# Five engine orders of an attention and expert kernel laid anew, with x's tiles and the first key piece loaded first

## The diff under test

All five lists of units are rewritten, with the same units in other places and some of them in other banks. In the prologue SP issues the four tiles of x and the first key piece ahead of the context; the last big weight (W2, SW3) is scaled and subtracted after the conversion of the next batch's context (CN) where it came before it; six more row maxima of batch 0 stay in the prologue's list on DVE. In ATTEND0 three half or whole key projections come before the second score unit, in ATTEND one key projection before the first. In LAST some values steps and denominators stand next to each other, and the first expert output left over from batch 2 (W2_1') moves from behind the output projection to the middle of the attention. The matmuls that keep TensorE busy before the first transposes write another bank. No computation is added or removed.

```diff
@@ -78,6 +78,7 @@
     LN_STEPS = 8
     BUSY_BEFORE = (8, 6, 5, 5)
     BETWEEN_TILES = 3
+    BUSY_BANK = 4
 
     with ExitStack() as st:
         def sb(name, shape, dt):
@@ -304,105 +305,105 @@
 
         PROLOGUE = {
             "PE": (
-                "XT0@6 XT1@0 XT2@5 XT3@2 K0h@4 K0 Q0h@7 Q0 Q1h@6 B@4 B@2 B@0 Q1 K1h@7 B@2 B@4 K1 Q2h@0 B@2 B@4 "
-                "K2h@1 K2 B@2 B@4 Q2 B@2 Q3h@7 B@4 K3h@6 B@2 K3 B@4 B@0 Q3 B@4 V0h@3 B@0 V0 B@0 V1h@5 B@0 B@2 V1 "
-                "B@0 V2h@6 B@2 B@0 B@4 V2 V3h@7 B@0 B@2 MT0@6 V3 B@4 B@0 BO0@6 "),
+                "XT0@2 XT1@0 XT2@3 XT3@5 K0h@6 K0 Q0h@3 Q0 Q1h@2 B@6 B@0 B@4 K1h@3 K1 B@0 B@6 Q1 K2h@5 B@6 B@0 "
+                "K2 Q2h@4 B@0 Q2 B@0 B@2 K3h@7 K3 B@2 B@0 V0h@6 B@4 B@2 V0 V1h@0 V1 B@2 B@4 B@6 Q3h@1 Q3 B@4 B@2 "
+                "V2h@0 V2 B@4 B@2 B@6 V3h@1 V3 B@4 MT0@3 B@6 B@2 BO0@0 B@2 B@4 B@6 "),
             "ACT": (
-                "CT0 CT1 CT2 XT0 CT3 SK0 XT1 SQ0 XT2 SK1 XT3 SQ1 K0 SK2 Q0 SQ2 SK3 Q1 SQ3 K1 SH0 SW0 SH1 Q2 K2 "
-                "SH2 Q3 SW1 K3 SM0 V0 V1 SW2 SH3 V2 SW3 MT0 CN0 CN1 CN2 V3 CN3 "),
+                "CT0 CT1 XT0 CT2 SK0 CT3 XT1 XT2 SQ0 XT3 SK1 SQ1 K0 SK2 Q0 SQ2 SK3 K1 SH0 Q1 SQ3 SW0 K2 Q2 K3 "
+                "SH1 SW1 V0 SH2 SW2 V1 Q3 SH3 V2 SM0 CN0 MT0 CN1 CN2 V3 CN3 SW3 "),
             "DVE": (
-                "CT0 ST MO IV NM0 NM1 CT1 NM2 NM3 SK0 XT0 XT1 XT2 SQ0 XT3 SB K0 Q0 B B B B B K1 B B Q1 B B B Q2 "
-                "K2 B B B B B B K3 B Q3 B B B SM0 "),
+                "ST MO IV NM0 NM1 CT0 CT1 NM2 SK0 NM3 XT0 SQ0 XT1 SB XT2 XT3 K0 Q0 B B B B B K1 B B Q1 B K2 B B "
+                "Q2 B B B K3 B B B B B B Q3 B B NG0 SM0 B B B B BO0 B B B B B "),
             "POOL": (
-                "IV CT2 CT3 SK1 SQ1 SK2 SQ2 SK3 SQ3 SW0 SW1 SW2 SW3 CN0 CN1 "),
+                "IV CT2 CT3 SK1 SQ1 SK2 SQ2 SK3 SQ3 SW0 SW1 SW2 CN0 CN1 CN2 CN3 SW3 "),
             "SP": (
-                "FC0 FX0 FX1 FX2 FX3 FC1 FI FK0 FK1 FC2 FC3 FB0 FQ0 FQ1 FK2 FB1 FH FE FK3 FQ2 FW_0 FV FQ3 FW_1 "
-                "FL FO FG FW_2 QS0 FW_3 "),
+                "FX0 FX1 FX2 FX3 FK0 FC0 FC1 FI FB0 FC2 FC3 FQ0 FB1 FQ1 FK1 FL FK2 FV FK3 FQ2 FQ3 FW_0 FE FH FG "
+                "FW_1 FW_2 FW_3 FO "),
         }
...
         ATTEND0 = {
             "PE": (
-                "S B'@0 S B'@2 S B'@0 S P0 B'@4 B'@6 P1 K0h@1 S K0 S S K1h@0 S S K1 S S P2 P3 S S P4 MT1'@1 DEN0 "
-                "S S K2h@1 S S K2 S XT0@0 P5 P6 P7 XT1@0 K3h@1 S S K3 S S P8 P9 S XT2@1 XT3@0 S S P10 DEN1 P11 S "
-                "Q0h@1 Q0 S S Q1h@0 S Q1 S P12 DEN2 P13 S Q2h@0 S Q2 Q3h@1 Q3 P14 P15 "),
+                "K0h@1 B'@2 K1h@0 S S K0 S B'@2 S K1 S S P0 P1 S S P2 S B'@6 P3 B'@4 S K2h@1 S MT1'@0 P4 S S K2 "
+                "XT0@0 S S P5 DEN0 XT1@0 S S P6 P7 S S K3h@0 XT2@1 S K3 S XT3@1 P8 P9 DEN1 S S Q0h@1 S Q1h@0 S S "
+                "Q0 S Q1 S S P10 P11 DEN2 S Q2h@1 Q2 S Q3h@0 Q3 S P12 P13 P14 P15 "),
             "ACT": (
-                "X X X X X X X X X K0 X X CO0 X K1 X MT1' X X X NM0 NM1 K2 XT0 NM2 X CO1 XT1 X X X K3 X X NM3 X "
-                "XT2 X XT3 OH0 X X CO2 X X Q0 X OH1 Q1 X X X OH2 Q2 Q3 "),
+                "X X X X K0 X X K1 X X X CO0 X NM0 X MT1' NM1 X X XT0 X NM2 X K2 X XT1 X NM3 X CO1 X XT2 X XT3 "
+                "K3 X X X X X X X OH0 Q0 X Q1 X OH1 X CO2 Q2 X X OH2 Q3 "),
...
             "POOL": (
-                "CN2' CN3' IV BZ0 BO0 OL0 BO1 BZ1 BZ2 OL1 BO2 OL2 BZ3 BO3 "),
+                "BZ0 IV OL0 OL1 BO0 BO1 OL2 BZ1 BO2 BZ2 BZ3 BO3 "),
...
         ATTEND = {
             "PE": (
-                "S S K0h@0 S B'@6 B'@2 K0 S S K1h@1 S S K1 S S P0 P1 P2 P3 S S K2h@0 S K2 S S P4 MT1'@1 P5 S S "
-                "K3h@1 XT0@0 S S P6 DEN0 P7 S S K3 XT1@0 S S P8 P9 DEN1 S XT2@0 S XT3@1 S P10 P11 S S Q0h@0 S "
-                "Q1h@1 Q0 S Q1 S S Q2h@0 S Q2 Q3h@1 Q3 DEN2 P12 P13 P14 P15 "),
+                "K0h@0 K0 S S K1h@1 S S K1 S S P0 P1 S S K2h@0 S S K2 S S DEN0 MT1'@1 P2 P3 S S K3h@1 S K3 S S "
+                "XT0@0 P4 P5 P6 XT1@1 S P7 XT2@0 S S XT3@1 P8 DEN1 P9 S S Q0h@0 S Q0 S S Q1h@1 S Q2h@0 S S Q1 S "
+                "P10 DEN2 P11 S S Q2 S Q3h@1 Q3 P12 P13 P14 P15 "),
...
         AFTER = {
             "PE": (
-                "DEN3 B@6 B@4 B@0 V0h@2 V0 OP0@4 B@2 B@6 OP1@5 PO0 PO1 B@0 B@6 OP2@4 PO2 OP3@3 PO3 V1h@0 T0@1 "
-                "B@6 B@4 V1 T1@2 V2h@3 B@0 B@4 B@6 V2 T2@2 T3@1 V3h@0 B@6 B@4 B@2 V3 LG0@6 W1_0h@0 B@4 B@6 W1_0 "
-                "W1_1h@1 W1_1 GT0@2 W1_2h@0 GB0@2 GB1@6 B@4 W1_2 GB2@1 GB3@7 B@2 W1_3h@6 B@4 W1_3 W2_0h@1 B@4 "
-                "B@2 B@6 W2_1h@0 MT0@5 W2_0 B@2 B@6 B@4 W2_1 W2_2h@3 B@6 B@0 W2_2 B@4 B@6 W2_3h@2 W2_3 "),
+                "B@4 B@6 DEN3 V0h@2 B@4 B@0 B@6 V0 OP0@4 OP1@5 B@2 B@0 PO0 PO1 OP2@7 PO2 OP3@6 PO3 B@0 B@4 V1h@3 "
+                "T0@7 V1 T1@6 V2h@2 B@0 B@6 B@4 V2 T2@1 T3@3 V3h@2 B@4 B@6 B@0 V3 LG0@4 W1_0h@2 W1_0 W1_1h@4 B@6 "
+                "B@0 W1_1 GT0@3 W1_2h@5 B@2 GB0@0 GB1@4 GB2@1 GB3@7 W1_2 W1_3h@0 B@2 B@4 W1_3 B@2 W2_0h@1 B@4 "
+                "W2_1h@0 B@6 B@2 W2_0 B@4 B@6 W2_1 W2_2h@3 B@0 B@4 MT0@2 W2_2 B@6 B@0 W2_3h@2 W2_3 B@6 B@4 "),
...
         LAST = {
             "PE": (
-                "S B'@2 S B'@0 S S B'@2 S B'@0 S P0 S S P1 S S P2 S S MT1'@1 P3 S S DEN0 S P4 S P5 S S P6 S S P7 "
-                "S S DEN1 P8 S S P9 S S P10 S S W2_1h'@0 S P11 DEN2 S P12 S S P13 P14 P15 DEN3 OP0@4 OP1@1 PO0 "
-                "PO1 OP2@2 PO2 OP3@5 PO3 W2_1' T0@1 W2_2h'@2 T1@3 W2_3h'@5 W2_2' T2@6 T3@3 W2_3' LG0@7 W1_0h@1 "
-                "W1_0 W1_1h@4 W1_1 GT0@6 W1_2h@7 GB0@6 GB1@3 GB2@5 GB3@4 W1_3h@2 W1_2 W1_3 W2_0h@0 W2_1h@2 "
-                "W2_2h@6 W2_0 W2_1 W2_2 W2_3h@5 W2_3 "),
+                "S B'@0 S B'@2 S B'@0 S B'@2 S B'@0 S S P0 S S P1 S S P2 S P3 S S MT1'@2 DEN0 P4 S S P5 S S P6 S "
+                "S P7 S S DEN1 S S P8 P9 S S W2_1h'@0 S S W2_1' S S P10 DEN2 P11 S S P12 P13 P14 DEN3 P15 OP0@1 "
+                "OP1@2 PO0 PO1 OP2@4 PO2 OP3@1 PO3 W2_2h'@0 T0@7 T1@5 W2_3h'@3 W2_2' T2@2 T3@1 W2_3' LG0@0 "
+                "W1_0h@5 W1_0 W1_1h@1 W1_1 GT0@4 W1_2h@2 GB0@4 GB1@6 GB2@0 GB3@5 W1_2 W1_3h@7 W1_3 W2_0h@2 "
+                "W2_1h@1 W2_2h@0 W2_0 W2_1 W2_2 W2_3h@7 W2_3 "),
...
             "DVE": (
-                "B' B' B' B' B' AA1 NG1' AA2 AA3 AA5 DEN0 AA6 AA7 AA9 AA10 DEN1 AA11 AA13 DEN2 AA14 DEN3 PO0 PO1 "
-                "SN0 SN1 MN0 IN0 PO2 SN2 PO3 SN3 MN1 IN1 T0 T1 T2 T3 LG0 GA GB0 GB1 GB2 GB3 W2_0 W2_1 W2_2 W2_3 "),
+                "B' B' AA1 B' AA2 NG1' AA3 AA5 AA6 DEN0 AA7 AA9 DEN1 AA10 AA11 AA13 DEN2 AA14 DEN3 PO0 PO1 SN0 "
+                "SN1 MN0 PO2 SN2 IN0 PO3 SN3 MN1 IN1 T0 T1 T2 T3 LG0 GA GB0 GB1 GB2 GB3 W2_0 W2_1 W2_2 W2_3 "),
...
@@ -1419,7 +1420,7 @@
             def keep_busy(matmuls):
 
                 for _ in range(matmuls):
-                    pe.matmul(den[:, :], zeros[:, 0:P], zeros, start=True, stop=True)
+                    pe.matmul(work[BUSY_BANK], zeros[:, 0:P], zeros, start=True, stop=True)
 
             pe.wait_ge(zeros_set.sem, 1)
             pe.wait_ge(first_x_in[0].sem, DMA)
```

More of the change, by code:

```diff
@@ L323, in xattn_moe_kernel @@
             "PE": (
[3 rows of a table removed]
[3 rows of a table added]
             "ACT": (
-                "X X X X X X X X X K0 X X CO0 X K1 X MT1' X X X NM0 NM1 K2 XT0 NM2 X CO1 XT1 X X X K3 X X NM3 X "
-                "XT2 X XT3 OH0 X X CO2 X X Q0 X OH1 Q1 X X X OH2 Q2 Q3 "),
+                "X X X X K0 X X K1 X X X CO0 X NM0 X MT1' NM1 X X XT0 X NM2 X K2 X XT1 X NM3 X CO1 X XT2 X XT3 "
+                "K3 X X X X X X X OH0 Q0 X Q1 X OH1 X CO2 Q2 X X OH2 Q3 "),
             "DVE": (
-                "NG0' B' B' B' B' B' B' B' BO0' B' B' B' B' B' AA1 ST AA2 AA3 MO NG1' K0 DEN0 K1 AA5 XT0 K2 AA6 "
-                "AA7 XT1 K3 AA9 AA10 XT2 XT3 DEN1 AA11 Q0 AA13 Q1 DEN2 AA14 AA15 Q2 Q3 "),
+                "ST AA1 MO K0 B' B' K1 NG1' AA2 AA3 XT0 AA5 AA6 XT1 K2 AA7 XT2 DEN0 XT3 K3 AA9 DEN1 AA10 AA11 Q0 "
+                "AA13 Q1 DEN2 AA14 Q2 AA15 Q3 "),
             "POOL": (
-                "CN2' CN3' IV BZ0 BO0 OL0 BO1 BZ1 BZ2 OL1 BO2 OL2 BZ3 BO3 "),
+                "BZ0 IV OL0 OL1 BO0 BO1 OL2 BZ1 BO2 BZ2 BZ3 BO3 "),
             "SP": (
-                "LC' KS0' MT0' LX' QS1' KS1' MT1' KS0 LX QS0 KS1 QS1 "),
+                "LC' QS0' LX KS0' MT0' LX' KS1' QS1' MT1' KS0 KS1 QS0 QS1 "),
         }
@@ L339, in xattn_moe_kernel @@
             "PE": (
[3 rows of a table removed]
[3 rows of a table added]
             "ACT": (
-                "X X X X X X X K0 X K1 X X X CO0 X X K2 X MT1' NM0 X X X XT0 X NM1 CO1 X X K3 XT1 NM2 X NM3 X X "
-                "X XT2 XT3 X X X X Q0 X OH0 X Q1 X X Q2 CO2 OH1 Q3 OH2 "),
+                "X X X X K0 X X K1 X X X X X K2 MT1' X CO0 X X X NM0 X XT0 K3 NM1 NM2 X XT1 X NM3 CO1 X X XT2 "
+                "XT3 X X X OH0 Q0 X X X X X Q1 OH1 X CO2 X Q2 X X Q3 OH2 "),
             "DVE": (
-                "B' B' B' B' B' B' B' B' B' B' B' B' AA1 AA2 K0 ST MO AA3 K1 NG1' K2 AA5 AA6 XT0 DEN0 AA7 K3 XT1 "
```

(41 more changed lines are left out.)

## The computation

```python
def attention(query, key, value):            # 16 heads of 32, 512 tokens a batch, f32
    q, k, v = proj(query, Wq, bq), proj(key, Wk, bk), proj(value, Wv, bv)
    p = softmax(einsum('bhqd,bhkd->bhqk', q, k) / sqrt(32), axis=-1)
    return merge_heads(einsum('bhqk,bhkd->bhqd', p, v)) @ Wo.T + bo

def experts(x):                              # 8 experts of rank 64, 2 of them per token
    gates, idx = top_k(x @ Wg.T + bg, 2)
    gates = softmax(gates)
    h = gelu(einsum('nd,erd->enr', x, W1), approximate=False)
    out = 2.0 * einsum('enr,edr->ned', h, W2)
    return sum over the 2 chosen of gates * out[idx]

x = x + attention(layernorm(x), ctx, ctx)    # x and ctx: (32, 512, 512) f32
x = x + experts(layernorm(x))
```

## The kernel as it stood

| | |
|---|---|
| time, three runs | 470.94, 495.68, 496.23 us (median 495.68) |
| profiled execution | 470.84 us, its span 469.1 us |
| spans of the eight cores | 467.2 to 469.1 us |
| PE busy | 455.0 us (97%) |
| DVE busy | 403.6 us (86%) |
| ACT busy | 286.1 us (61%) |
| POOL busy | 171.9 us (37%) |
| PE in the chain that ended last | 88% |

### Profiler output for the unedited kernel

One profiled execution on the slowest core, in us unless ns is written; L12 is line 12 of the kernel. 1 busy time (PEld: TensorE's weight loads), 2 busy tenths in 40 slices (PEclk: granted clock), 3 DMA queues, 4 the chain that ended last, 5 costly groups with the idle time before them and its releaser, 6 DMA issues.

```text
span 469.1 us, 7281 instructions; the slowest of 8 cores (467.2 to 469.1 us)
## 1 busy us (share of the span) xinstructions
PE 455.0 (97%) x2717; PEld 178.4 (38%) x2717; DVE 403.6 (86%) x523; ACT 286.1 (61%) x398; POOL 171.9 (37%) x178
## 2 busy tenths in 40 slices
PE   5799999999999999999999999999999999999997
PEld 2333333443345333344344333334344431224543
DVE  3889998999998979898998987899999999986642
ACT  2686769986145647997225737898306379971461
POOL 0439762156342650203724460302726040211132
PEclk9999999999999999999999999999999999999999
DMA  8873962302450022001445013000442000000003
GB/s 219 228 213 85 233 170 58 67 1 51 102 142 1 1 92 89 2 0 29 103 100 131 0 69 112 2 1 4 100 104 62 3 1 2 23 2 0 24 2 133
DMA packets 30403, 32.43 MB, mean 69 GB/s; under 512 B 5472, under 2 KB 22048, under 8 KB 30368
## 3 DMA queue, kind: packets, MB, share of 16 engines
q1 hardware_dynamic: 30368, 31.96, 26.4%
HBM read 15.10 MB, written 4.19 MB: 41 GB/s over the span
## 4 chain that ended last, share of the span: by engine, by line
PE 88%; DVE 4%; ACT 4%; DMA 1%; POOL 1%; issue 1%; SPq 0%; DVEq 0%; ACTq 0%; POOLq 0%
PE work L1203 12%; PE scores L1291 12%; PE work L1306 12%; PE work L1204 11%; PE work L1205 11%; PE scores L1203 6%; PE scores L1205 5%; PE scores L1204 5%; PE work L1326 3%; PE work L1347 3%; PE scores L1347 2%; DMA x_buf<-x 1%; PE work L1252 1%; PE work L1384 1%; DVE maxima L1118 1%
## 5 line engine op out<-in xcount | busy, mean ns | idle before, releaser
L888 ACT ACTIVATE shared<-scores 128x1024 f32<-128x1024 f32 x96 | 95.5, 1030 | 19.3 <-PE scores L1291 18.3
L1118 DVE TENSOR_REDUCE maxima<-scores 128x2 f32<-128x1024 f32 x67 | 80.2, 1217 | 9.8 <-PE scores L1347 8.8
L535 DVE TENSOR_TENSOR shared<-shared 128x2048 f32<-128x2048 f32 x32 | 73.5, 2298 | 1.9 <-ACT shared L888 1.2
L1118 DVE TENSOR_REDUCE maxima<-work 128x2 f32<-128x1024 f32 x61 | 72.9, 1217 | 1.3 <-PE scores L1347 1.0
L757 POOL TENSOR_TENSOR o_lo<-o_buf,o_hi 128x512 f16<-128x512 f32 x16 | 28.3, 1771 | 117.1 <-ACT o_hi L857 117.1
L1291 PE MATMUL scores<-q_stack,k_stack 97*128 97x512 f16 x256 | 70.3, 381 | 0.6 <-ACT shared L888 0.3
L682 POOL TENSOR_TENSOR ln_tmp<-ln_tmp,minus_half 128x2 f32<-128x2 f32 (+1 forms) x30 | 17.2, 573 | 84.3 <-DVE ln_tmp L1013 82.9
L1306 PE MATMUL work<-shared,v_buf 128*32 128x512 f32 x384 | 48.0, 600 | 0.0
L836 ACT ACTIVATE xn<-x_buf,ln_tmp 128x512 f32<-128x512 f32 x28 | 22.0, 813 | 38.7 <-POOL ln_tmp L682 30.5
L1291 PEld LDWEIGHTS scores<-q_stack,k_stack 97*128 97x128 f16 x256 | 20.1, 97 | 49.8 <-ACT shared L888 20.0
L535 DVE TENSOR_TENSOR shared<-shared,ctx_buf 128x2048 f32<-128x2048 f32 x15 | 35.7, 2382 | 0.9
(11 more groups left out here) (245 smaller groups left out, 996.1 us busy)
## 6 DMA issues: line engine op xcount, KB each, us to landing
q_stack<-q_hi SPq DMA_DIRECT2D x64, 64.0 KB, 2.1
k_stack<-k_hi SPq DMA_DIRECT2D x64, 64.0 KB, 2.0
out<-x_buf SPq DMA_DIRECT2D x16, 256.0 KB, 2.1
ctx_buf<-ctx SPq DMA_DIRECT2D x3, 1024.0 KB, 7.5
x_buf<-x SPq DMA_DIRECT2D x3, 1024.0 KB, 6.4
shared<-w_t SPq DMA_DIRECT2D x2, 1024.0 KB, 7.8
q_stack<-q_lo SPq DMA_DIRECT2D x32, 64.0 KB, 2.0
k_stack<-k_lo SPq DMA_DIRECT2D x32, 64.0 KB, 2.0
```

Source lines behind the costliest of these rows:

```text
L535: engine.tensor_tensor(prob_sum[:, heads, :], before[:, heads, :], probs[s % RING][:, heads, :], ALU.add).then_inc(sums.sem, 1)
L888: act.activation(probs[s % RING][:, 2 * pr:2 * pr + 2, :], pairs[bank_of[i, "S", unit] // 2][:, :, :], ACT.Exp, scale=EXP_SCALE).then_inc( ...
L1118: dve.tensor_reduce(maxima[:, HT * g + 2 * pr:HT * g + 2 * pr + 2, qt], pairs[bank_of[i, "B", n] // 2][:, :, :], AX_X, ALU.max)\
```

## Forecast, written ahead of the run

TensorE was taken to bound the kernel, busy 104.80 of 105 us. From 470.8 us, 0.3 came off for the middle, 1.2 for x first and 1.3 for the end, with 0.5 added for late exponentials: 468.5 us, range 464 to 473.

## On the chip

The edit hardly moved the run time (-0.32%).

| | before | after |
|---|---|---|
| executions, lowest to highest | 470.94 to 496.23 us | 469.65 to 521.09 us |
| median of nine | 471.62 us | 494.61 us |
| the same at the undisturbed clock | 470.94 to 471.62 us | 469.65 to 470.04 us |
| ratio there, 95% interval | | 0.9968 (0.9954 to 0.9982) |
| span of the profiled execution, slowest core | 469.1 us | 467.9 us |

The median of after is 494.61 us only because six of its nine executions ran with one die or both at a lower granted clock, against four of nine of before; where the clock is undisturbed the change makes the kernel 0.3% faster, 1.5 us of 471 (0.8 to 2.2).

What follows compares the result with a forecast made beforehand.

Steps and rivals of the forecast that it cites:

- The middle: Some 315 us of the kernel, batches 1 and 2 included: only switches between kinds of matmul can give, 0 to 0.5 us gained.
- one or two: In ATTEND and AFTER: runs of maxima and of values steps counted as before within this margin; gain 0 to 0.5 us.
- The end: Last stage: fewer switches and one leftover expert output out of the tail, 1.3 us off for both.
- about three switches fewer: Last stage: values steps put in runs avoid these switches between kinds of matmul, at 0.2 us each, giving 0.6 us.
- this move: Last stage: one leftover expert output, 12 matmuls, leaves the tail, where TensorE waits for others, for 0.5 to 1 us.
- The start: Prologue and ATTEND0: x first takes 1.2 us off; the first exponential, 5 to 6 us later, adds 0.5 us.
- The first term: Prologue: with x first, one 256 KB tile fewer lies ahead, at 218 GB/s 1.2 us off.
- The other way out: From batch 0 on: late first exponential delays DVE, 5 us carries to the end less the start's gain, 474.5 us; no separate chance.
- The stated time: Whole kernel: 468.5 us, 464 to 473, where the clock is undisturbed; within 2% of before given 0.93.
- the last step of the forecast: Whole kernel: 468.5 us forecast as measured where the clock is undisturbed, as in the profiled execution.

## Afterwards

### Why the prediction missed

At the undisturbed clock the kernel took 469.65 to 470.04 us, 0.9968 (0.9954 to 0.9982) of the kernel before, 1.5 us less where 2.3 was forecast. It is faster because its end is 1.63 us and its start 0.74 us shorter, and by so little because its middle is 1.08 us longer (means of the eight cores of the profiled executions, between the last values steps of the batches).

- **The middle is the step that failed**, in sign. Batches 1 and 2 were to gain 0 to 0.5 us, because their lists have "as many runs of maxima and of values steps as before, within one or two"; they lost 1.08. From the last values step of one batch to that of the next it was 108.24 to 108.28 us on every core and is 108.63 to 108.67 on all eight in batch 1. The new lists of this part alone, in the kernel before, gave 108.83 and 108.65, so these lists are the cause. The "one or two" was taken as nothing, though it has a sign and a price. In each such stretch TensorE begins nine runs of matmuls on 32 columns (values steps, denominators, the transposes of maxima) where it began seven, and sixteen on 32 rows (maxima) where it began fifteen, and so changes its tiling 47 times for 43, a direct change from one kind to the other counted once. Each change puts 0.10 us between the starts of two matmuls (0.31 us where it is 0.215 without one), so four more make the 0.40; with 0.10 us taken off for every change the two kernels have the same 103.95 us left. One more run of values steps put into the kernel before, two changes, cost 0.24 us by itself, and another 1.0 us because the half projection moved for it was then missing between two score units. The Trainium skill, TensorEngine Tiling (Array Packing), section Tiling Modes, says that "changing tiling mode (not just tile) drains the TensorE"; the trace agrees with such a price, 0.10 us for each change.
- **The rest of the middle's loss**, 0.28 us as a mean, is a wait on five of eight cores in batch 2, up to 0.6 us, for a row of maxima brought by DMA. The new lists issue it 3.6 us ahead of the scores that need it, where it was 9.3, and it landed 3.60 to 4.20 us after its issue on these cores against 1.8 to 2.0 elsewhere. The kernel with the same middle lists and six matmuls back in the tail met this on one of eight cores. Why it lands late stays open.
- **The end is the main cause of the measured gain.** From the last values step of batch 2 to the end it is 132.97 us for 134.60, and the largest part is six matmuls of batch 2's last expert outputs, moved from behind the output projection to between two score units of the last attention. Put back alone, they made the tail 1.27 us longer (45.55 for 44.28) and the attention no shorter (88.64 for 88.69). TensorE waited there for exponentials, 0.65 and 0.31 us, and the six filled just that wait: from the score units around it to the next values step it is 3.17 us with them and 3.16 without. The rest is about 0.4 us, with seven changes of tiling fewer (74 to 67), worth 0.7 us by the price above, an estimate, and other waits against it. The prediction took 1.3 us off for the end, half for about three switches fewer at 0.2 us (a price that stood on no row; the trace has 0.20 for two changes, in and out), half for this move. The size was near, but it counted 12 moved matmuls, and the other half of this unit had been in the attention already. Nor do the last lists give this alone: in the kernel before they gained 0.86 us, and the rest came only with the new lists ahead of them.
- **The start** was forecast to gain 1.2 us by x's place in the queue and to lose 0.5 while the first exponentials wait; it gained 0.74 (117.15 to 116.41 at the last values step of batch 0). The first term holds as a mechanism: with the first context tile alone put ahead of x again the first transpose came 1.3 us later as the mean of eight cores, and at the last values step of batch 0 it was still 1.4 (118.69 for 117.29, cores 4 to 7). That the sum fits is in part luck, as the loss lies elsewhere. The first transpose came 0.92 us sooner and the first query projection only 0.39; from there on nothing more was lost and 0.35 us gained. TensorE stood still there for 0.41 and 0.57 us, and it changed tiling seven times less between start and mark (56 to 49), about 0.7 us by the price above, an estimate. The first exponential came 3.0 us later and not 5 to 6, as the context conversions ahead of it began 5.5 us sooner and not 3.5.
- **The other way out**, a delay of 5 us that DVE can't make up and that goes through to the end, did not come: behind the late exponential the last values step of batch 0 was 0.74 us early.
- **The stated time** was 468.5 us with 464 to 473, and the median is 494.61: the last step of the forecast takes the undisturbed clock for the whole and has no term for a lower one, though two of the three times of the kernel before were already 495.68 and 496.23 us.

### What to carry to other kernels

When an engine is busy for 99.8% of a period, the order of its work still counts: count the changes of tiling with their sign (here 0.10 us each), and look where one kind of unit waits for another engine, because filler of just that length was free there, while the same six matmuls cost their full 1.27 us in the tail. Two orders of the same work are best compared by marks that both pass with the same work done, core by core; here two of them, 108.25 us apart, repeat to hundredths of a microsecond where whole executions leave an interval of 0.3%. A DMA that mostly lands in 1.9 us needed more than twice that as a margin here: with 3.6 us it was late on five cores of one execution. A single tile ahead of the first needed one in the queue cost its whole transfer, 1.3 us, and it was not absorbed later.

### What the runs showed of the hardware that was not expected

- Six matmuls of 512 columns start 0.215 us apart (408.08 to 409.37 us in the kernel after, core 4), though the rows give each as 0.38 us. The Trainium skill, TensorE: Matmul & The Clock Gate, section Part 2: What happens when you issue a matmul, has 215.7 ns for it; the trace agrees. By the row's own 0.38 us the moved work would have looked like 2.3 us instead of 1.3.
- In the kernel before, batches 1 and 2 took 108.25 us each on all eight cores within 0.03 us, while the cores differed by up to 1.9 us at the last values step of batch 0 (116.35 to 118.25): what a core had lost by then it did not make up in these batches.
- The granted clock fell for short stretches also on a die that was otherwise at full clock: to 0.81 to 0.96 between 24 and 32 us on four cores of two kernels, or to 0.81 to 0.86 for 16 us in batch 1. One stretch of 4 us at 0.83 cost 0.64 us, more than the whole effect of the middle lists in a batch.
